# Mixture of experts behind a graph network: the expert outputs' chain, the weights' low parts and the second weights' buffers rearranged

## What was changed

The chain of an output pair is cut into five pieces on VectorE; the scaling by the gate goes to ScalarE. The second pair's bias stands ahead of the next expert's hidden subtractions, and its other four pieces follow subtractions 2, 3, 4 and 5. The low parts of both weights are subtracted on VectorE, after the next expert's input and before the first pair's chain; GpSimd keeps the mask and the scatter. The high and low parts of `w2` have two buffers each, so ScalarE rounds the next `w2` right behind the next `w1`, and no longer waits for the matmuls of the pair. The load of the next raw `w2` stands ahead of the wait on the scattered rows. `X` gives its space to the expert part's buffers. The rest of the kernel is as it was.

```diff
-        w2h, w2l = (sb(name, [P, FT, D], F32R) for name in ("w2h", "w2l"))
+        w2h, w2l = ([sb(f"{name}{k}", [P, FT, D], F32R)[:, :, :] for k in range(2)] for name in ("w2h", "w2l"))
...
+                sp.wait_ge(w2l_done, i * 2 + (k + 1))
+                sp.dma_start(we2[:, :, :], w2v[:, bass.ds(i * (2 * FT) + (k + 1) * FT, FT), :]).then_inc(w2_raw, 16)
...
-                sp.wait_ge(w2l_done, i * 2 + (k + 1))
-                sp.dma_start(we2[:, :, :], w2v[:, bass.ds(i * (2 * FT) + (k + 1) * FT, FT), :]).then_inc(w2_raw, 16)
...
-            def lows_and_rows(i, k, first, last):
-
-                if not last:
-                    pool.wait_ge(w1h_done, i * 2 + (k + 2))
-                    nc.gpsimd.tensor_tensor(w1l[:, :, :], we1[:, :, :], w1h[:, :, :].bitcast(F32), ALU.subtract).then_inc(w1l_done, 1)
+            def masks_and_rows(i, k, first, last):
+
                 for p in range(2):
                     pool.wait_ge(yv_done, i * 4 + (2 * k + p + 1))
 
                     nc.gpsimd.tensor_tensor(ymask, yv, yv, ALU.subtract).then_inc(mask_done, 1)
-                    if p and not last:
-                        pool.wait_ge(w2h_done, i * 2 + (k + 2))
-                        nc.gpsimd.tensor_tensor(w2l[:, :, :], we2[:, :, :], w2h[:, :, :].bitcast(F32), ALU.subtract).then_inc(w2l_done, 1)
                     pool.wait_ge(y_ready, i * 4 + (2 * k + p + 1))
                     pool.sem_inc(pool_go, 1)
                     for s in range(2 * p, 2 * p + 2):
@@ -568,7 +563,7 @@
                             in_=yo[:, s, :], in_offset=None, bounds_check=N - 1, oob_is_err=False,
...
-                        for a, b in ((hidh, w2h), (hidl, w2h), (hidh, w2l)):
+                        for a, b in ((hidh, w2h[k]), (hidl, w2h[k]), (hidh, w2l[k])):
...
+            def y_scaled(i, k, p):
+
+                act.wait_ge(y_read, i * 4 + (2 * k + p + 1))
+                for n in range(2):
+                    c = nc.scalar.activation(yv[:, n, :], yv[:, n, :], ACT.Copy, scale=erest[k][:, 2 * p + n, D + 1:D + 2])
+                c.then_inc(yv_done, 1)
+
             def highs(i, k, first, last):
-                if not first:
-                    act.wait_ge(w2_raw, i * 32 + 16 * (k + 1))
-                    act.wait_ge(pe_y, i * 4 + 2 * k)
-                    nc.scalar.copy(w2h[:, :, :], we2[:, :, :]).then_inc(w2h_done, 1)
                 for f in range(FT):
                     act.wait_ge(pe_hid, i * (2 * FT) + (k * FT + f + 1))
                     if not first or f >= 4:
@@ -999,11 +997,21 @@
                                          bias=expert_bias(i, k, f)).then_inc(hidf_done, 1)
                     act.wait_ge(hidf_done, i * (2 * FT) + (k * FT + f + 1))
                     nc.scalar.copy(hidh[:, f, 0:USED], hidf[:, f % 4, :]).then_inc(hidh_done, 1)
+                    if f == 1 and not first:
+                        if k:
+                            y_scaled(i, 0, 1)
+                        else:
+                            y_scaled(i - 1, 1, 1)
                 if not last:
 
+                    in_high(i * 2 + (k + 2))
                     act.wait_ge(w1_raw, i * 32 + 16 * (k + 2))
                     nc.scalar.copy(w1h[:, :, :], we1[:, :, :]).then_inc(w1h_done, 1)
-                    in_high(i * 2 + (k + 2))
+                    act.wait_ge(w2_raw, i * 32 + 16 * (k + 2))
+                    nc.scalar.copy(w2h[1 - k], we2[:, :, :]).then_inc(w2h_done, 1)
+                y_scaled(i, k, 0)
+                if last:
+                    y_scaled(i, k, 1)
...
-            def y_pair(i, k, first, p):
-
-                er, m = erest[k], 2 * k + p + 1
+            def y_bias(i, k, p):
+
+                m = 2 * k + p + 1
                 dve.wait_ge(pe_y, i * 4 + m)
                 if p == 0:
                     dve.wait_ge(be2_in[k], i * 16 + 16)
                     dve.wait_ge(erest_in[k], i * 16 + 16)
                 nc.vector.tensor_tensor(yv, bank[6 + p][:, :].rearrange("p (s d) -> p s d", s=2),
                                         be2[:, k:k + 1, :].broadcast_to([P, 2, D]), ALU.add).then_inc(y_read, 1)
-                dve.wait_ge(y_read, i * 4 + m)
-                for s in range(2):
-                    c = nc.vector.tensor_scalar(yv[:, s, :], yv[:, s, :], er[:, 2 * p + s, D + 1:D + 2], None, ALU.mult)
-                c.then_inc(yv_done, 1)
+
+            def y_infinite(i, k, first, p):
+
+                m = 2 * k + p + 1
                 dve.wait_ge(yv_done, i * 4 + m)
                 nc.vector.tensor_scalar(ya, yv, FLT_MAX, NAN_TO_NUM_INF, ALU.is_gt, ALU.mult)
                 if not first:
                     for s in range(2 * p, 2 * p + 2):
                         dve.wait_ge(y_sent[s], i * 32 + 16 * k)
-                to = yo[:, 2 * p:2 * p + 2, :]
-                nc.vector.tensor_scalar(to, yv, -FLT_MAX, -NAN_TO_NUM_INF, ALU.is_lt, ALU.mult).then_inc(y_step, 1)
+                nc.vector.tensor_scalar(yo[:, 2 * p:2 * p + 2, :], yv, -FLT_MAX, -NAN_TO_NUM_INF, ALU.is_lt, ALU.mult).then_inc(y_step, 1)
+
+            def y_either(i, k, p):
+
+                m = 2 * k + p + 1
                 dve.wait_ge(y_step, i * 12 + (3 * m - 2))
-                nc.vector.tensor_tensor(ya, ya, to, ALU.add).then_inc(y_step, 1)
+                nc.vector.tensor_tensor(ya, ya, yo[:, 2 * p:2 * p + 2, :], ALU.add).then_inc(y_step, 1)
+
+            def y_masked(i, k, p):
+
+                m = 2 * k + p + 1
                 dve.wait_ge(y_step, i * 12 + (3 * m - 1))
                 dve.wait_ge(mask_done, i * 4 + m)
                 dve.sem_inc(dve_go, 1)
                 nc.vector.copy_predicated(yv, ymask.bitcast(U32), ya).then_inc(y_step, 1)
+
+            def y_sum(i, k, p):
+
+                m = 2 * k + p + 1
                 dve.wait_ge(y_step, i * 12 + 3 * m)
-                nc.vector.tensor_tensor(to, yv, er[:, 2 * p:2 * p + 2, 0:D], ALU.add).then_inc(y_ready, 1)
+                nc.vector.tensor_tensor(yo[:, 2 * p:2 * p + 2, :], yv, erest[k][:, 2 * p:2 * p + 2, 0:D], ALU.add).then_inc(y_ready, 1)
                 dve.wait_ge(y_ready, i * 4 + m)
 
             in_low(H)
@@ -1390,19 +1409,33 @@
             def lows_and_y(i, k, first, last):
                 if not first:
 
-                    if k:
-                        y_pair(i, 0, isinstance(i, int) and i == 0, 1)
-                    else:
-                        y_pair(i - 1, 1, False, 1)
+                    pi, pk, early = (i, 0, isinstance(i, int) and i == 0) if k else (i - 1, 1, False)
+                    y_bias(pi, pk, 1)
                 for f in range(FT):
                     dve.wait_ge(hidh_done, i * (2 * FT) + (k * FT + f + 1))
                     nc.vector.tensor_tensor(hidl[:, f, 0:USED], hidf[:, f % 4, :], hidh[:, f, 0:USED].bitcast(F32),
                                             ALU.subtract).then_inc(hidl_done, 1)
+                    if not first:
+                        if f == 2:
+                            y_infinite(pi, pk, early, 1)
+                        elif f == 3:
+                            y_either(pi, pk, 1)
+                        elif f == 4:
+                            y_masked(pi, pk, 1)
+                        elif f == 5:
+                            y_sum(pi, pk, 1)
                 if not last:
                     in_low(i * (2 * H) + (k + 2) * H)
-                y_pair(i, k, first, 0)
-                if last:
-                    y_pair(i, k, False, 1)
+                    dve.wait_ge(w1h_done, i * 2 + (k + 2))
+                    nc.vector.tensor_tensor(w1l[:, :, :], we1[:, :, :], w1h[:, :, :].bitcast(F32), ALU.subtract).then_inc(w1l_done, 1)
+                    dve.wait_ge(w2h_done, i * 2 + (k + 2))
+                    nc.vector.tensor_tensor(w2l[1 - k], we2[:, :, :], w2h[1 - k].bitcast(F32), ALU.subtract).then_inc(w2l_done, 1)
+                for p in range(2 if last else 1):
+                    y_bias(i, k, p)
+                    y_infinite(i, k, first and p == 0, p)
+                    y_either(i, k, p)
+                    y_masked(i, k, p)
+                    y_sum(i, k, p)
```

More of the change, by code:

```diff
@@ L82, in gnn_moe_program @@
         rows = sb("rows", [P, TILES, ROW])
-        X = sb("X", [P, H, NPAD])
         work = sb("work", [P, 8192])
@@ L139, in gnn_moe_program @@
         with ExitStack() as gnn:
+            X = gnn.enter_context(nc.sbuf_tensor("X", [P, H, NPAD], F32))
             A = [gnn.enter_context(nc.sbuf_tensor(f"A{i}", [P, TILES * WMAX], F32)) for i in range(2)]
         with ExitStack() as end:
+            end.enter_context(nc.sbuf_tensor("X_above", [P, H, NPAD], F32))
             xres = end.enter_context(nc.sbuf_tensor("xres", [P, H, NPAD], F32))
@@ L569, in lows_and_rows @@
                         ).then_inc(y_sent[s], 16)
-            experts(pool, lows_and_rows)
+            experts(pool, masks_and_rows)
         @block.tensor
@@ L979, in _ @@
             act.wait_ge(w2_raw, 16)
-            nc.scalar.copy(w2h[:, :, :], we2[:, :, :]).then_inc(w2h_done, 1)
```

(3 more changed lines are left out.)

## What the kernel has to compute

```python
def block(x):                                    # x: 3125 rows of 256
    x = x + gnn(layernorm(x))                    # two graph convolutions, 53125 edges, batch norms
    h = layernorm(x)                             # the expert part, with 8 experts
    probs = softmax(h @ gate_w + gate_b)
    idx, prb = argmax(probs), max(probs)
    C = ceil(1.25 * 3125 / 8)                    # 489 slots for each expert
    buf = scatter(h, idx, position, C)           # [8, C, 256]; rows beyond C are dropped
    hmid = relu(einsum('ecd,edf->ecf', buf, w1) + b1)     # 256 -> 1024
    ybuf = einsum('ecf,efd->ecd', hmid, w2) + b2          # 1024 -> 256
    y = ybuf[idx, position] * prb * kept
    return x + nan_to_num(y, nan=0.0, posinf=1e4, neginf=-1e4)
```

## Where the time went without the edit

| what | value |
|---|---|
| median of 3 runs | 1171.99 us (1170.38 to 1173.22) |
| the profiled execution | 1170.92 us, its span 1169.2 us |
| busy share of the span | TensorE 88%, VectorE 48%, ScalarE 28%, GpSimd 15% |
| 1038.5 to 1065.1 us, one expert's period: busy | TensorE 24.98, VectorE 20.23, ScalarE 14.12, GpSimd 15.49 us; granted TensorE clock 1.00 |
| 1065.1 to 1093.2 us, the next period: busy | TensorE 26.01, VectorE 21.18, ScalarE 14.10, GpSimd 17.37 us; granted clock 0.94 |
| hidden low part (L1399), 128x490, VectorE | 667 ns each, 8 per expert |

### Profiler output for the unedited kernel

The page is one execution under the profiler, slowest core; times in us unless marked ns, Lnnn a source line. Parts: engine busy times, 40 slices in busy tenths (PEclk is TensorE's granted clock), DMA queues, the critical chain, the costliest instruction groups (busy, mean ns, idle before and its releaser), DMA issues.

```text
span 1169.2 us, 12769 instructions
## 1 busy us (share of the span) xinstructions
PE 1026.9 (88%) x4847; PEld 746.3 (64%) x4847; DVE 565.8 (48%) x1412; ACT 322.0 (28%) x545; POOL 170.2 (15%) x125
## 2 busy tenths in 40 slices
PE   4899999999999999929999999999456099999984
PEld 3578777777777776716855555555342088888874
DVE  4559876676767664041100000000487157777774
ACT  2543222122222212071000000000453155554550
POOL 2400000000000000000000000000003526666562
PEclk9999999999999999969999999999768599999996
DMA  5122504325050522200184444410224543333320
GB/s 158 35 113 90 212 23 190 132 81 206 8 212 1 212 110 102 91 1 1 66 309 159 140 161 155 140 53 1 114 99 81 186 144 130 122 130 122 130 77 6
DMA packets 43914, 131.54 MB, mean 113 GB/s; under 512 B 4551, under 2 KB 29326, under 8 KB 42444
## 3 DMA queue, kind: packets, MB, share of 16 engines
q1 hardware_dynamic: 38604, 119.94, 28.4%
q0 software_dynamic: 4176, 9.72, 2.9%
q10 hardware_dynamic: 1072, 1.05, 0.3%
HBM read 67.39 MB, written 65.67 MB: 114 GB/s over the span
## 4 chain that ended last, share of the span: by engine, by line
PE 73%; DVE 14%; ACT 5%; issue 4%; POOL 2%; DMA 1%; DVEq 0%; POOLq 0%; ACTq 0%; SPq 0%
PE bank L657 45%; PE bank L633 12%; PE bank L829 4%; PE bank L620 4%; PE bank L606 4%; DVE rows L1383 3%; ACT work L998 1%; ACT X L949 1%; DVE rows L1379 1%; PE bank L814 1%; POOL out_x L566 1%; DVE hidl L1399 1%; POOL expert_rows L545 1%; ACT X L951 1%; DVE work L1385 1%
## 5 line engine op out<-in xcount | busy, mean ns | idle before, releaser
L657 PE MATMUL bank<-A,rows 128*128 128x400 f32 (+2 forms) x1800 | 553.0, 457 | 1.2 <-ACT A L877 0.7
L657 PEld LDWEIGHTS bank<-A,rows 128*128 128x128 f32 x1800 | 314.8, 190 | 167.6 <-DVE rows L1048 0.9
L633 PEld LDWEIGHTS bank<-work 128*128 128x128 f32 x1250 | 162.4, 191 | 42.5 <-DVE work L1097 4.2
L1197 DVE BATCH_NORM_STATS2 bst<-X 128x6 f32<-128x400 f32 (+2 forms) x72 | 34.9, 515 | 293.2 <-ACT X L887 287.8
L1097 DVE TENSOR_SCALAR work<-iota_f,work 128x125 f32<-128x125 f32 x625 | 172.5, 340 | 0.0
L877 ACT COPY A<-bank 128x500 f32<-128x500 f32 (+1 forms) x157 | 90.2, 575 | 297.4 <-PE bank L633 297.4
L633 PE MATMUL bank<-work 128*128 128x125 f32 x1250 | 166.6, 276 | 0.8 <-DVE work L1097 0.4
L1095 DVE TENSOR_TENSOR work<-iota_f,work 128x512 f32<-128x512 f32 (+1 forms) x157 | 107.9, 687 | 110.1 <-PE bank L633 110.0
L545 POOL DMA_INDIRECT expert_rows<-rows,slot_i x25 | 26.8, 1072 | 853.4 <-DVE slot_i L1332 846.4
L887 ACT ACTIVATE X<-bank,cols 128x400 f32<-128x400 f32 (+2 forms) x36 | 18.8, 551 | 279.3 <-PE bank L657 278.7
L829 PE MATMUL bank<-w2h,hidh 128*128 128x256 f32 x256 | 81.7, 319 | 11.7 <-DVE hidl L1399 11.7
(11 more groups left out here) (160 smaller groups left out, 884.0 us busy)
## 6 DMA issues: line engine op xcount, KB each, us to landing
adj<-A SPq DMA_DIRECT2D x7, 5000.0 KB, 13.6
A<-adj SPq DMA_DIRECT2D x30, 1000.0 KB, 4.8
work<-in_L_ffn_w SPq DMA_DIRECT2D x16, 1024.0 KB, 8.1
expert_rows<-fill SPq DMA_DIRECT2D x32, 257.0 KB, 15.1
rows<-expert_rows SPq DMA_DIRECT2D x8, 516.0 KB, 3.9
rows<-expert_rows SPq DMA_DIRECT2D x8, 512.0 KB, 9.1
xn_rows<-X SPq DMA_DIRECT2D x1, 3200.0 KB, 10.8
xres<-xn_rows SPq DMA_DIRECT2D x1, 3200.0 KB, 11.7
```

The costliest lines, as they stand in the source:

```text
L633: mm = nc.tensor.matmul(bank[Q_BANKS[q % len(Q_BANKS)]][:, i * MC:(i + 1) * MC], hotR[:, r, :], valR[:, r, :], start=True, stop=True)
L657: mm = nc.tensor.matmul(bank[2 * (m % 2) + fo][:, 0:w], rows[:, hi, fo * P:(fo + 1) * P], A[b % 2][:, hi * w:(hi + 1) * w], start=(hi == 0 ...
```

## On the chip

Change in run time: -2.7%.

The changed kernel takes 1139.94 us (median of 4 runs, 1138.33 to 1143.16), against 1171.47 us for the kernel before (4 runs). The ratio is 0.9733, with a 95% interval of 0.9708 to 0.9758. The profiled execution took 1138.33 us, its span 1136.6 us.

What follows compares the result with a forecast made beforehand. TensorE's work of 23.1 us per expert was to set a period of 23.3 us instead of 27.2 us; over seven periods that saves 27 us, with the tail unchanged, giving 1145 us, range 1138 to 1155 us.

Steps and rivals of the forecast that it cites:

- TensorE's own work as the new period: Expert part: first product 10.6 us, transposes 1.0 us, second product 11.5 us, together 23.1 us per expert, setting the period.
- the forecast period of 23.3 us: Expert part: one expert's period after the change, down from 27.2 us; over seven periods 27 us gained.
- GpSimd's subtraction holds VectorE's copy: Second pair's predicated copy takes 5.07 us while GpSimd subtracts the weights' low parts; undisturbed about 0.8 us.
- the rival forecast of 1187 us: Low parts cost VectorE 4.6 us each, copies stay long, VectorE's 29.4 us per expert sets the period; slower had chance 0.03.
- VectorE is busy 21 us of 23, so it keeps up: Per expert, VectorE gains two subtractions of at most 2.8 us each, loses about 4.3 us of copy and scaling.
- The second w2 buffer only removes a wait: Expert part: the new buffer and the earlier load only remove waits; no separate size given.
- The clock: Clock of 0.94 in some periods may rise as gaps close, a few us more; residual hidden-part waits take as much back.

## Review

### Why the prediction was right, and where its account of the cause was not

**The outcome.** The change gained 31.5 us (1171.47 to 1139.94 us), with a ratio of 0.9733, where 27 us and 1145 us had been forecast; the time is inside the range of 1138 to 1155 us. The main cause is that TensorE no longer waits in the expert part: one expert's period fell from 27.36 us to 23.03 us. Six such periods are 6 x 4.33 = 26.0 us, and the stretches of the first and the last expert are shorter by 1.3 and 3.4 us; together that is the 30.7 us by which the expert part, from its first transpose to its last matmul, became shorter (220.5 to 189.8 us). Two things had to go together for the whole of it. With only the weights' low parts moved from GpSimd to VectorE the kernel took 1156.2 us; with all of the change but that, 1171.2 us, as much as the kernel before it (1170.7 us); with all but the spread of the second pair's chain, 1155.3 us. Taking the low parts off GpSimd is worth 14.5 us alone, and the spread (with ScalarE's scaling behind its second relu instead of ahead of the first) is worth another 15.3 us, but only then. The kernel without the spread differs from the one with the low parts moved alone by the scaling on ScalarE, the second `w2` buffers, the earlier load and the place of one subtraction, and is 1.0 us faster, which is within the runs' spread: these bring nothing that shows without the spread. Whether the spread would do as much with the scaling left on VectorE was not tried.

**TensorE's own work as the new period: right.** It was summed from steps of 0.22 us and 0.12 us to 23.1 us, and the chain after shows 10.64 + 0.87 + 11.51 = 23.02 us, without a gap. The sum had the transposes at 1.0 us, where they take 0.87 us, and a further 0.2 us per expert was added for waits that did not come; the forecast period of 23.3 us was 0.3 us too long, over seven periods 2 us. The old period was taken as 27.2 us, from one bias to the next; from one input's low part to the next it is 27.36 us, another 1 us. The expert part of the profiled execution also began 2.0 us earlier; its graph part led by 2 us long before the code that changed. The start of the first expert's low part lay anywhere from 933.3 to 937.1 us in the seven kernels' profiles, so that is a difference of single executions and no gain of the change.

**GpSimd's subtraction holds VectorE's copy: right.** The copy of 5.07 us is 0.76 us now, and the low parts take VectorE 2.29 us each, so the rival forecast of 1187 us, with 4.6 us for each and copies as long as before, did not come. It is no slowness of the copy itself: in the kernel with all of the change but the low parts, an ordinary subtraction of two SBUF operands took 5.00 us instead of 0.67 us, from 0.14 us after GpSimd's start to 0.52 us after its end; in the kernel with w1's low part alone on GpSimd, one of 2.29 us took 6.19 us. An operation that reads PSUM and SBUF was not held: VectorE's bias in the kernel before ran 0.69 us from 1038.52 us, inside GpSimd's subtraction from 1034.99 to 1039.61 us. The Trainium skill, page "SBUF — State Buffer", section "Who interferes with whom", says that a VectorE instruction with two SBUF inputs contends with a GpSimd instruction that reads SBUF, and that the one that comes second waits for the whole of the first. These rows agree: 0.14 us behind, VectorE waited for all of it. Which one comes second is not the whole story here, and the measurement decides. In one period of the kernel before, an addition of the second pair with both operands in SBUF began at 991.72 us, 0.48 us ahead of GpSimd's mask, and took 6.67 us instead of 0.69 us: it ended 0.56 us behind the end of the mask and the `w2` subtraction that followed it (992.20 to 997.83 us). With the low parts moved alone the same addition began at 1040.34 us, 0.49 us ahead of the mask (1040.83 to 1041.90 us), and took 2.11 us. By the recorded starts an operation of VectorE that has begun first is thus held as well, when it is still running as GpSimd's begins.

**"VectorE is busy 21 us of 23, so it keeps up": the step that failed, though its conclusion held for the full change.** VectorE is busy for 18.2 us, so even the sum was high; the low parts take 2.29 us and not 2.8 us, and 20.2 us with 5.6 us for them, less 4.3 us of the copy and 1.4 us of the scaling, comes to 20.1 us and not to 21. But the sum was the wrong measure. With the low parts moved alone, and with all but the spread, VectorE was busy for 18.6 to 21.5 us in the periods looked at, TensorE's work was 23.02 us, and yet the period was 25.25 and 25.10 us.

What counts is the loop. With the chain in one piece it runs over the next input's low part, the weights' low parts, the first pair's chain, the second pair's bias and chain with its waits for the scaling and for GpSimd's mask, and only then the first hidden subtraction, which frees the `hidf` buffer that ScalarE's fifth relu needs; from there ScalarE goes on in steps of 1.2 us. The wait of that relu was 4.73 us before, 2.16 us with the low parts moved alone, and 0.52 and 0.79 us with all but the spread, where ScalarE itself had begun late; in the expert of the changed kernel that was looked at it has none. The time from the second pair's bias to the first hidden subtraction was 10.4, 8.0, 6.1 and 0.66 us in these four, but it is one link of the loop and does not set the period by itself. With one buffer for each part of `w2` it is 3.9 us, and the mean period is 23.10 us. With the low part of `w1` alone on GpSimd it is 0.61 us, and the period is 25.17 us, for there ScalarE's scaling waits 1.98 and 2.34 us for the late bias in the two periods looked at; with both low parts on GpSimd it is some 2.5 us, and the period is 27.28 us, for there a later hidden subtraction is held.

The prediction gave the whole wait to GpSimd's subtractions and the spread no term of its own; about half of the gain is the spread's. That VectorE kept up in the changed kernel was therefore partly luck: the sum that was to show it has no part in which the order of the pieces counts. The expectations written for the kernel with the low parts moved alone and for that with all but the spread repeated the fault: at most 1145 and 1144 us, where 1156.2 and 1155.3 us came.

**The second w2 buffer only removes a wait: right.** With one buffer for each part of w2 the kernel took 1141.6 us, within the changed kernel's own spread of runs. There the copy waited 3.97 us for TensorE's last product, but ScalarE stands idle for 3.47 us at that place in the changed kernel too, and the first relu began 1.85 us behind the start of the first product instead of 1.45 us. The earlier load of w2 was not tried by itself.

**The clock: named as a possible extra, and it was part of the gain.** Before, the granted clock fell to 0.50, the lower level of 1.2 GHz, behind some gaps of TensorE. These stretches of the kernel before show one such fall:

```profile
1030.00:1032.00 2.00, 1.54 (x9) 1.05 (x8) 1.07 (x3) 1.94 (x5) 1.19 (x1) 1.00 0.32 115
1032.00:1034.00 2.00, 0.97 (x5) 0.59 (x4) 1.28 (x2) 1.97 (x3) 0.00 (x0) 0.75 0.18 13
1034.00:1036.00 2.00, 2.00 (x10) 2.00 (x11) 0.59 (x2) 1.84 (x3) 1.01 (x1) 0.50 0.74 243
1036.00:1038.00 2.00, 2.00 (x17) 2.00 (x17) 0.65 (x2) 0.00 (x0) 2.00 (x1) 0.90 0.42 123
```

TensorE was busy for 1.54 and 0.97 of 2 us, the clock fell, and from 1034 to 1036 us TensorE had work throughout and did it at the lower level. The waits are the larger part all the same: two periods of the kernel before ran at a clock of 1.00 from one bias to the next and took 26.6 and 26.0 us, about 3 us more than the 23.03 us of the changed kernel. The changed kernel has no gaps and 1.00 in every period from the second product of the first expert on.

### What to carry to other kernels

Before spreading work over engines, compare not only each engine's busy time with the period but the loop of waits between them: follow one ring buffer from its release to its next use, and count what stands ahead of the instruction that frees it in its engine's order. The length of one link does not tell the length of the loop: of two kernels here, the one with the shorter link had the longer period. GpSimd arithmetic on SBUF did not run in parallel with VectorE work on two SBUF operands; here, moving it to VectorE cost 2.29 us of VectorE's time for each 4.62 us of GpSimd's and was the cheaper place. When two edits aim at the same wait, run each alone: here one was worth nothing until the other was in.

### What the runs showed that was not expected

GpSimd's subtraction for w1 was dear too, though it had been thought to lie in slack. With that one alone back on GpSimd, the changed kernel took 1156.2 us instead of 1139.9 us, a loss of 16.2 us, about as large as that of the whole spread, because VectorE's next operation also reads two SBUF operands and was stretched from 2.29 to 6.19 us. A full clock is no sign that the gaps are closed: with the chain in one piece a period at clock 0.93 took 24.84 us and its neighbour at 1.00 took 25.68 us. And the changed kernel still has VectorE and GpSimd in each other's way: beside GpSimd's mask of the first pair (1.27 us from 1027.24 us) one of VectorE's comparisons took 1.26 us, where the same operation on the second pair took 0.42 us. TensorE waits for none of it there.
